# Two-layer recurrence: injections of eight steps into PSUM banks of their own, copied out by VectorE

## The edit

Before, an injection covered four steps with 8 products of 32 columns. After, it covers eight steps with products of 64 columns into a bank of its own (`terms`), and VectorE copies the terms by half groups of four steps into the four banks where the recurrent products are added; for layer 1 it adds the bias in that copy. VectorE also copies layer 0's states to `early`, which layer 1's injection reads. The injections are cut into six parts of four products, one after each of steps 1 to 6 of the loop, and the output product moves from step 3 to step 0. Layer 0 is now sixteen steps ahead of layer 1. The loads of x become one per eight steps in place of two. The core of the diff:

```diff
-    LEAD = 2 * GROUP
-    SIDES = STEP_LOOP // GROUP
-    ROWS, HALF = STEP_LOOP * B, GROUP * B
+    ROWS = STEP_LOOP * B
+    HALF_STEPS = STEP_LOOP // 2
...
+        early, late = sb("early", [128, J, STEP_LOOP, B]), sb("late", [128, J, STEP_LOOP, B])
...
-        sums = [[t[:, 0:J * HALF].rearrange("p (j t b) -> p j t b", j=J, t=GROUP) for t in bank[2 * l:2 * l + 2]]
-                for l in range(2)]
+        by_step = lambda t, n: t[:, 0:J * n * B].rearrange("p (j t b) -> p j t b", j=J, t=n)
+        sums = [[by_step(t, HALF_STEPS) for t in bank[2 * l:2 * l + 2]] for l in range(2)]
+        terms = [by_step(t, STEP_LOOP) for t in bank[4:6]]
         p_fc = bank[6]
-        loaded, zeroed = sem("loaded"), sem("zeroed")
-        x_loaded = [sem(f"x_loaded{q}") for q in range(SIDES)]
+        slot = lambda layer, s: sums[layer][s // HALF_STEPS][:, :, s % HALF_STEPS]
...
-            def inject_x(s, j):
-                moving = x[:, s % STEP_LOOP:s % STEP_LOOP + GROUP].rearrange("c t b -> c (t b)")
+            def inject(layer, j, weights, moving, start):
                 for q in range(QUADS):
-                    tile(0, s, GROUP, j, q, w_x[:, j, q], moving, j == 0)
-            def inject_state(s, i, j):
-                moving = h[0][:, i, s % STEP_LOOP:s % STEP_LOOP + GROUP].rearrange("p t b -> p (t b)")
-                for q in range(QUADS):
-                    tile(1, s, GROUP, j, q, w_up[:, i, j, q], moving, False)
+                    mm = pe.matmul(terms[layer][QUAD * q:QUAD * q + QUAD, j].rearrange("p t b -> p (t b)"),
+                                   weights[:, q], moving.rearrange("p t b -> p (t b)"), start=start, stop=False,
+                                   skip_group_check=True, tile_position=(0, QUAD * q))
+                return mm
+            def inject_x(j):
+                mm = inject(0, j, w_x[:, j], x[:], j == 0)
+                if j == J - 1:
+                    mm.then_inc(injected[0], 1)
+            def inject_state(n):
+                i, j = divmod(n, J)
+                mm = inject(1, j, w_up[:, i, j], early[:, i], n == 0)
+                if n == J * J - 1:
+                    mm.then_inc(injected[1], 1)
...
-            def step(ahead, at, s1, x_side, loads, groups):
-                pe.wait_ge(h_ready[0], at + (ahead + 1))
-                recur(0, ahead)
-                if s1 is not None:
-                    pe.wait_ge(h_ready[1], at + (s1 + 1))
-                    recur(1, s1)
-                k = ahead % GROUP
-                behind = ahead - k - GROUP
-                if k == 0:
-                    pe.wait_ge(x_loaded[x_side], loads)
-                    for j in range(J):
-                        inject_x(ahead + GROUP, j)
-                if k in (1, 2) and behind >= 0:
-                    if k == 1:
-                        pe.wait_ge(biased, groups)
-                    for j in range(J):
-                        inject_state(behind, k - 1, j)
-            for t in bank[2:4]:
-                pe.matmul(t[:, 0:J * HALF], w_up[:, 0, 0].rearrange("p q u -> p (q u)"), w_fc[:, 0],
-                          start=True, stop=True).then_inc(opened, 1)
-            pe.wait_ge(x_loaded[0], 16)
+            def steps(v, below, above):
+                for s in range(STEP_LOOP):
+                    pe.wait_ge(h_ready[0], v * STEP_LOOP + (2 * STEP_LOOP + s + 1))
+                    if s % HALF_STEPS == 0:
+                        pe.wait_ge(opened[0], v * 2 + (5 + s // HALF_STEPS))
+                    recur(0, s)
+                    if above:
+                        pe.wait_ge(h_ready[1], v * STEP_LOOP + (s + 1))
+                        if s == 0:
+                            pe.wait_ge(opened[1], v * 2 + 1)
+                        recur(1, s)
+                        if s == 0:
+                            pe.wait_ge(copied, v * 2 + 2)
+                            pe.wait_ge(fc_free, v + 1)
+                            outputs()
+                    if below and 1 <= s <= J * J:
+                        if s == 1:
+                            pe.wait_ge(staged, v * 2 + 4)
+                            if above:
+                                pe.wait_ge(opened[1], v * 2 + 2)
+                        inject_state(s - 1)
+                    if s == J * J + 1:
+                        pe.wait_ge(x_loaded, v * 16 + 64)
+                    if J * J < s <= J * J + J:
+                        inject_x(s - J * J - 1)
+            for t in bank[0:4]:
+                pe.matmul(t[:, 0:J * HALF_STEPS * B], w_up[:, 0, 0].rearrange("p q u -> p (q u)"),
+                          w_fc[:, 0], start=True, stop=True).then_inc(marked, 1)
...
-                inject_x(0, j)
-            for n in range(LEAD):
-                step(n, 0, None, (n // GROUP + 1) % SIDES, 16 * ((n // GROUP + 1) // SIDES + 1), n // GROUP)
+                inject_x(j)
+            steps(-2, False, False)
+            steps(-1, True, False)
             with pe.Fori(0, LOOPS) as m:
-                loop = pe.snap(m)
-                for s in range(STEP_LOOP):
-                    part = s // GROUP + 1
-                    step(s + LEAD, loop * STEP_LOOP, s, part % SIDES, loop * 16 + 16 * (part // SIDES + 2),
-                         loop * SIDES + (s // GROUP + 2))
-                    if s == GROUP - 1:
-                        pe.wait_ge(copied, loop * SIDES + 2)
-                        pe.wait_ge(fc_free, loop + 1)
-                        outputs()
-                    if s == STEP_LOOP - 1:
-                        pe.wait_ge(copied, loop * SIDES + 3)
-            pe.wait_ge(copied, LOOPS * SIDES + 2)
+                steps(pe.snap(m), True, True)
...
-            def set_bias(side):
-                term = lambda n: bias[:, :, n:n + 1].broadcast_to([128, J, HALF])
-                dve.tensor_tensor(sums[1][side].rearrange("p j t b -> p j (t b)"), term(0), term(1), ALU.add)\
-                   .then_inc(biased, 1)
-            dve.wait_ge(opened, 2)
-            for side in range(SIDES):
-                set_bias(side)
+            def keep_late(side):
+                dve.tensor_copy(late[:, :, halves[side]], h[1][:, :, halves[side]]).then_inc(copied, 1)
+            def keep_early(side):
+                dve.tensor_copy(early[:, :, halves[side]], h[0][:, :, halves[side]]).then_inc(staged, 1)
+            def open_x(side):
+                dve.tensor_copy(sums[0][side], terms[0][:, :, halves[side]]).then_inc(opened[0], 1)
+            def open_state(side):
+                part = halves[side]
+                dve.tensor_tensor(sums[1][side].rearrange("p j t b -> p j (t b)"),
+                                  terms[1][:, :, part].rearrange("p j t b -> p j (t b)"),
+                                  bias_sum[:].broadcast_to([128, J, HALF_STEPS * B]), ALU.add).then_inc(opened[1], 1)
+            def steps(v, below, above):
+                if above:
+                    add_bias(v)
+                    dve.wait_ge(h_ready[1], v * STEP_LOOP + (HALF_STEPS + 1))
+                    keep_late(0)
+                dve.wait_ge(h_ready[0], v * STEP_LOOP + (2 * STEP_LOOP + HALF_STEPS + 1))
+                if below:
+                    dve.wait_ge(injected[1], v + 2)
+                keep_early(0)
+                if below:
+                    if above:
+                        dve.wait_ge(copied, v * 2 + 3)
+                    open_state(0)
+                dve.wait_ge(injected[0], v + 4)
+                dve.wait_ge(staged, v * 2 + 5)
+                open_x(0)
+                dve.wait_ge(h_ready[0], v * STEP_LOOP + (3 * STEP_LOOP + 1))
+                keep_early(1)
+                open_x(1)
+                if above:
+                    dve.wait_ge(h_ready[1], v * STEP_LOOP + (STEP_LOOP + 1))
+                    keep_late(1)
+                if below:
+                    open_state(1)
...
             def tanh(layer, n, s):
                 act.wait_ge(summed[layer], n + 1)
-                act.activation(h[layer][:, :, s % STEP_LOOP], sums[layer][s // GROUP % 2][:, :, s % GROUP], ACT.Tanh)\
-                   .then_inc(h_ready[layer], 1)
-            for n in range(LEAD):
-                tanh(0, n, n)
+                act.activation(h[layer][:, :, s], slot(layer, s), ACT.Tanh).then_inc(h_ready[layer], 1)
+            for n in range(2 * STEP_LOOP):
+                tanh(0, n, n % STEP_LOOP)
...
-                    tanh(0, loop * STEP_LOOP + (s + LEAD), s + LEAD)
+                    tanh(0, loop * STEP_LOOP + (s + 2 * STEP_LOOP), s)
```

More of the change, by code:

```diff
@@ L41 @@
 STEP_LOOP = 8
-GROUP = 4
 QUAD = 32
@@ L952, in recurrence @@
         w_up = sb("w_up", [128, J, J, QUADS, QUAD])
-        bias = sb("rnn_bias", [128, J, 2])
+        bias, bias_sum = sb("rnn_bias", [128, J, 2]), sb("bias_sum", [128, J, 1])
         w_fc, fc_bias = sb("w_fc", [128, J, C]), sb("fc_bias", [128, C])
         h = [sb(f"h{l}", [128, J, STEP_LOOP, B]) for l in range(2)]
-        late = sb("late", [128, J, STEP_LOOP, B])
```

(123 more changed lines are left out.)

## The program it belongs to

```python
def _rnn_layer(inp, W_ih, W_hh, b_ih, b_hh):
    pre = jnp.einsum('bsi,hi->bsh', inp, W_ih) + (b_ih + b_hh)
    h0 = jnp.zeros((inp.shape[0], W_hh.shape[0]), dtype=inp.dtype)
    def step(h, p_t):
        h = jnp.tanh(p_t + h @ W_hh.T)
        return (h, h)
    _, hs = jax.lax.scan(step, h0, jnp.swapaxes(pre, 0, 1))
    return jnp.swapaxes(hs, 0, 1)

h = _rnn_layer(x, W_ih_0, W_hh_0, b_ih_0, b_hh_0)
h = _rnn_layer(h, W_ih_1, W_hh_1, b_ih_1, b_hh_1)
return h @ fc_w.T + fc_b
```

## Where the time went without the edit

| | |
|---|---|
| time, median of 3 runs | 5032.09 us (5030.96 to 5034.8) |
| the profiled execution: its own time | 5034.42 us |
| its span | 5032.6 us |
| TensorE busy (products / weight loads) | 4736.6 us (94%) / 3953.7 us (79%) |
| VectorE, ScalarE busy | 1809.5 us (36%), 1948.7 us (39%) |
| `recur` products (line 1022) | 200960 records, 2408.5 us busy |
| injection products of layer 1 and layer 0 (line 1022) | 25120 and 12592 records, 597.9 and 261.6 us busy |

### Its profile

The page is one execution under the profiler, slowest core; times in us unless marked ns, Lnnn a source line. Parts: engine busy times, 40 slices in busy tenths (PEclk is TensorE's granted clock), DMA queues, the critical chain, the costliest instruction groups (busy, mean ns, idle before and its releaser), DMA issues. The chain is left out here.

```text
span 5032.6 us, 586133 instructions
## 1 busy us (share of the span) xinstructions
PE 4736.6 (94%) x271220; PEld 3953.7 (79%) x271220; DVE 1809.5 (36%) x4639; ACT 1948.7 (39%) x7566; POOL 787.1 (16%) x624
## 2 busy tenths in 40 slices
PE   8979998999997999999999999999999997999999
PEld 6766665444444999999999999999999996777777
DVE  5755555888885111111111111111111112455554
ACT  3421111223322444444444444444444443444454
POOL 1113332222221000000000000000000001444444
PEclk9989998999997999999999999999999998999999
DMA  1110000000000000000000000000000000000000
GB/s 41 41 31 1 0 0 10 8 9 9 9 7 19 5 5 5 5 5 5 5 5 5 5 5 5 5 5 5 5 5 5 5 5 24 19 15 18 15 18 11
DMA packets 112170, 50.86 MB, mean 10 GB/s; under 512 B 99901, under 2 KB 100862, under 8 KB 112110
## 3 DMA queue, kind: packets, MB, share of 16 engines
q1 hardware_dynamic: 110222, 48.17, 4.3%
q10 hardware_dynamic: 1888, 1.87, 0.1%
HBM read 30.68 MB, written 19.27 MB: 10 GB/s over the span
## 5 line engine op out<-in xcount | busy, mean ns | idle before, releaser
L1022 PE MATMUL bank<-rn_h,rn_w_hh 128*32 128x8 f32 x200960 | 2408.5, 179 | 85.8 <-ACT rn_h L1147 78.2
L1022 PEld LDWEIGHTS bank<-rn_h,rn_w_hh 128*32 128x32 f32 x200960 | 2130.7, 111 | 120.8 <-ACT rn_h L1147 113.3
L1147 ACT ACTIVATE rn_h<-bank 128x16 f32<-128x16 f32 x6280 | 1151.8, 183 | 1470.8 <-PE bank L1022 1231.5
L1022 PE MATMUL bank<-rn_h,rn_w_up 128*32 128x32 f32 x25120 | 597.9, 201 | 0.0
L1135 DVE COPY rn_late<-rn_h 128x64 f32<-128x64 f32 x784 | 145.4, 185 | 1094.8 <-ACT rn_h L1147 1094.8
L1118 DVE TENSOR_TENSOR rn_fc<-bank,rn_fc_bias 64x64 f32<-64x64 f32 x393 | 85.1, 216 | 1206.6 <-PE bank L1050 1206.6
L1244 PEld LDWEIGHTS bank<-ep_m_w,ep_m_hT 128*112 128x112 f32 x3584 | 383.8, 179 | 75.7 <-issue 66.8
L1022 PEld LDWEIGHTS bank<-rn_h,rn_w_up 128*32 128x32 f32 x25120 | 434.2, 110 | 4.2
L783 PE MATMUL bank<-ec_w_down,ec_hT 128*112 128x512 f32 x896 | 405.1, 600 | 29.2 <-DVE ec_weighted L904 29.2
L164 POOL MEMSET n_minus_half<- 112x8 f32 x4 | 0.4, 104 | 2674.3 <-POOLq L946 2631.4
L1295 ACT ACTIVATE ep_m_hT<-bank,ep_m_b 128x448 f32<-128x448 f32 x448 | 280.7, 633 | 287.1 <-PE bank L1236 265.2
(11 more groups left out here) (186 smaller groups left out, 4693.2 us busy)
## 6 DMA issues: line engine op xcount, KB each, us to landing
rn_rnn_x<-normed_turned SPq DMA_DIRECT2D x787, 8.0 KB, 1.9
wa_x<-in_x SPq DMA_DIRECT2D x28, 448.0 KB, 4.5
normed_turned<-ec_xT_rnn SPq DMA_DIRECT2D x28, 224.0 KB, 2.7
rnn_out<-rn_fc SPq DMA_DIRECT2D x392, 16.0 KB
ep_rnn<-rnn_out SPq DMA_DIRECT2D x28, 224.0 KB, 2.7
out<-ep_result SPq DMA_DIRECT2D x28, 224.0 KB, 2.3
ec_w_down<-in_ffn_w_down SPq DMA_DIRECT2D x1, 512.0 KB, 3.9
rn_w_hh<-in_rnn_w_hh SPq DMA_DIRECT2D x2, 256.0 KB, 2.9
```

The source lines that it names most:

```text
L1022: return pe.matmul(dst.rearrange("p t b -> p (t b)"), weights, moving, start=start, stop=False, skip_group_check=True, tile_position=(0, Q ...
L1147: act.activation(h[layer][:, :, s % STEP_LOOP], sums[layer][s // GROUP % 2][:, :, s % GROUP], ACT.Tanh)\
```

## Timing with the edit

The edit cost 0.93% of the run time.

| | before | after |
|---|---|---|
| median | 5032.37 us (5030.96 to 5034.8) | 5079.76 us (5076.64 to 5081.6) |
| ratio, 95% interval | | 1.0093 (1.0076 to 1.0111) |
| the profiled execution: own time, span | 5034.42, 5032.6 us | 5081.22, 5079.4 us |

The account below looks back on a forecast made before the run. The prediction took a serial chain of recurrent products and tanh, 0.75 us a step, to bound the recurrence. From 5032 us it took 59 us for slack and added 6 us for lead: 4979 us, range 4915 to 5040.

Parts of the forecast that it names:

- The step that failed: New VectorE copies have half a loop, about one step, to end; ScalarE and TensorE should find them done; no cost counted.
- The chain as a floor of 0.75 us: In the recurrence, recurrent products, tanh and their hand-over take 0.75 us a step, untouched by the change.
- The slack that absorbs late injections: TensorE gains 0.07 to 0.1 us slack a step, absorbing late injections: 0.15 us a loop, 392 x 0.15 = 59 us.
- most of 0.14: Part of that saving expected in the 0.99 us step whose loads run slowly and whose injection ends after the tanh.
- The turn of the loop stays: Where the loop turns over, the 0.24 us was expected to remain unchanged.
- The longer lead: Layer 0 leads by sixteen steps, not eight: 8 x 0.75 = 6 us more.
- The strongest way to the other side: One VectorE copy a loop ends late at the turn: 392 x 0.216 = 85 us, 5123 us; chance of slower 0.15.

## Afterwards

### Why the prediction was wrong

**The main cause.** The change slowed the kernel by 47 us (5032.4 to 5079.8 us) because it put second waits beside others in TensorE's instruction stream. Each of these takes an instruction of its own, up to 0.1 us of a sequencer that has no slack there. Leaving out two waits that a later one covers took 44 us off (5084.8, with the order of two waits turned round, to 5040.6 us). Moving the two waits for layer 0's terms to ScalarE took off another 63 us, with every copy and every injection unchanged, and the kernel then took 4977.6 us. In the other direction, two waits added to the kernel before, both satisfied long ago, cost 38 us, and two constant ones 42 us. By the step lengths of these runs the extra instructions cost about 0.30 us a loop of eight steps: 0.10 in steps 1 and 2, 0.10 in step 3 and 0.10 at the turn of the loop. The gains of the change gave about 0.2 of that back, so that the loop grew by 0.103 us.

**The step that failed** is the sentence that VectorE's copies have half a loop or a step in which to end, and that ScalarE and TensorE should find them done, so that the waits for them were priced at nothing. The copies were indeed done: at the turn the needed one ended at 3008.07 us and TensorE's next load came at 3008.62. What was left out is that asking costs time even where the answer is there. The diff showed the extra waits at steps 0, 1 and 4. The rows showed the turn of the loop 0.24 us above the floor, with TensorE's loads idle for 0.31 us, a sign that more instructions there would lie open. No term of the sum stood for it.

**The chain as a floor of 0.75 us** was right: before and after, undisturbed steps take 0.752 us with 16 or with 8 injection passes.

**The slack that absorbs late injections**, 0.15 us a loop, was right in kind and small in size. Step 6 went from 0.998 to 0.752 us, 0.246 where "most of 0.14" was expected: the tanh there had itself come 0.09 us late behind slow loads, and this went too. What step 4 gained (0.808 to 0.752) isn't slack: the output product moved from step 3 to step 0, and the two steps that it stretches took 1.63 us before and take 1.66 us with the covered waits left out. In the run with the waits on ScalarE the loop is 0.144 us shorter than before, nearly the 0.15 us forecast, and its 4977.6 us is close to the 4979 us that was predicted for the change. That the two agree within 2 us is in part luck: the larger gain of step 6 is set against small losses in steps 3 to 5, at the turn and in the lead, which the sum didn't have.

**The turn of the loop stays** was wrong: the last step grew from 0.958 to 1.063 us by the second wait at the loop's head, and came back to 0.971 when that wait left TensorE.

**The longer lead** was put at 6 us and took 12. In the traces the granted clock of TensorE is 0.50 over the whole lead of both kernels; it comes back to 1.00 at 1639 us before and at 1656 us after. Most steps there take 0.92 us, not the floor's 0.75, and three of the sixteen take 1.2, 2.0 and 1.9. The eight more steps cost 9 us, the first copies and two more products that open banks 1.8, and the first pass of the loop 0.9.

**The strongest way to the other side** had the right sign and twice the size, 91 us more against 47, by the wrong mechanism: no copy's length lay open on TensorE's path. The profile would have supported that story, since its releaser column puts 107.6 us of TensorE's idle time down to the copy. But the copies end in time, and when the waits were moved away and the copies kept, the time fell by 63 us.

What stays open: why the loads run slowly in certain steps (0.79 and 0.76 us for 64 in place of 0.64), in step 6 before the change and in step 3 after it. No run isolated it. Nor did one isolate how much of the gain comes from the even spread: with injections of 32 columns again, 96 passes a loop, but spread evenly and with the waits moved, the kernel took 5002.0 us, 32 less than before.

### What to carry to other kernels

Before adding a wait on an engine whose stream is full, count the instructions that it adds in that place: a satisfied wait cost up to 0.1 us each time round here, and nothing in some steps. Where an engine with idle time can wait instead (here ScalarE), move it there; where a later signal of an engine that works in order covers it, leave it out. When a page names a releaser for idle time, check in the timeline that the named instruction is one that the waiting engine needs, and when it ended. In a loop with a serial chain, spreading side work evenly over the steps can bring at least as much as making it cheaper; here that is likely, not shown.

### What the runs showed of the hardware

- Two control instructions in a row on TensorE's sequencer start about 0.10 us apart (0.097 to 0.109 in most loops), though the records show each as 0.03 to 0.05 us long; a product's load follows 0.08 us behind. It holds for register arithmetic and for a wait-only instruction on a constant. The Trainium skill, "Advanced Engine Details and Errata", section Sequencer Loop, says that control instructions are executed in the sequencer's microcode while other engine instructions can be read and queued. The trace agrees as far as loads that stood ahead of them go: ahead of step 4 four loads of the injection started between the two control instructions (3005.127 and 3005.225 us). But the load behind them started only after both, so where the stream was already late the overlap didn't hide the cost.
- The turn of a loop on TensorE takes 0.40 us on average from the last load to the next with one wait at its head and 0.53 with two; 0.21 us of it is the branch's record. It hardly depends on when the tanh ends: with the tanh 0.14 us later in its step it was 0.424 us in the loop shown, against 0.421.
- A pause in TensorE's stream can pay part of itself back: with 0.05 us more in one step, the next ran at the floor of 0.752 in place of 0.808 us.
- Ahead of the loop, at a granted clock of 0.50, a step of layer 0 alone took 0.92 us; in the loop, at 1.00, a step of both layers took 0.752. The tanh in it took 0.18 us at either.
